# Moving the first use of GpSimd's maximum over partitions from behind the hidden layer into the set-up

## The chip, the core and the metric

The kernel runs on one core of one Trainium2 chip. The metric is the device time of one execution in microseconds (us). The kernel before took 564.13 us, the median of three runs (563.41, 564.13 and 564.31). One more execution was profiled; all rows below come from it.

## What is computed

The reference is a small language tower over 16 sequences of 256 tokens with width 256: an embedding of the tokens, a block with linear attention and a hidden layer, and a gated feed-forward with 8-bit fake quantisation. Only the last part matters here, above all its two activation quantisations, each of which needs one maximum over all values of a tensor:

```python
def _act_fake_quant(x, clip_factor):
    scale = jax.nn.sigmoid(clip_factor) * jnp.max(jnp.abs(x)) / QMAX
    return jnp.clip(_ste_round(x / scale), -QMAX - 1.0, QMAX) * scale
...
xq = _act_fake_quant(x, clip_x[0])
gate = jnp.einsum('bsh,ih->bsi', xq, _weight_fake_quant(w_gate))
up = jnp.einsum('bsh,ih->bsi', xq, _weight_fake_quant(w_up))
h = _act_fake_quant(jax.nn.silu(gate) * up, clip_down[0])
return jnp.einsum('bsi,hi->bsh', h, _weight_fake_quant(w_down))
```

## The kernel before

Each engine has its own instruction stream, written out by hand, and the streams meet at semaphores. GpSimd's stream (POOL in the profile) is printed below; `after(pool, name, n)` makes it wait until a semaphore has the count n. The stages follow each other:

- The set-up loads weights and tables, splits them and makes the position table. POOL fills a few buffers (L1450 to L1458), and then waits for the bias loads and for `setup_done` (L1459, L1460). Its next instruction is the addition L1466 of the first layer normalisation, which needs the statistics `ag1` of the vector engine (DVE).
- `both_layers` runs attention and the hidden layer over 16 sequences. POOL does parts of the layer normalisations and of the splits into two halves there, all of it with elementwise instructions.
- The maximum of |x| for the first quantisation is made without POOL's reduce: DVE reduces each partition into `qs[:, 0:1]` (L1353, semaphore `amax_all`), multiplies it onto a diagonal, TensorE (PE) spreads it over the partitions and DVE takes the maximum of the result (L1355 to L1359).
- Behind `both_layers` POOL nevertheless runs a `partition_all_reduce` (L1552) of `qs[:, 0:1]` into `qs[:, 11:12]`. No instruction reads `qs[:, 11:12]`, and no engine waits for its semaphore `reduce_ready`.
- The gated stage goes over eight chunks (NB = 8) of 512 rows. The scalar engine (ACT) scales and rounds a chunk (L918, `x3s`), and the rounding offset and the clipping follow: for chunk 0 on DVE (L1373, L1375), for chunks 1 to 7 on POOL (L1558, L1562, in `whole_pool`). PE transposes the result (L671), ACT copies it (L931, `xqT`), PE multiplies it by the gate and up weights in six column blocks i (L686), ACT takes silu of gate (L936), DVE multiplies it by up (L1380) and takes the largest of the product (L1366). The order is software-pipelined: the transposes of chunk t+1 stand in PE's stream ahead of block i = 4 of chunk t, and the copy L931 in ACT's stream ahead of the silu of that block. PE's loop begins like this, with s = t - 1; the first gap holds the transposes of chunk t, the second the products of block i of chunk s:

```python
for i in range(IC):
    if i == 4 and live(t, NB):
        after(pe, "xq", t + 1)
        ...
    if live(s, NB):
        ...
```

- At the end of the stage DVE reduces the chunk maxima (L1391, `pmax_all`), POOL reduces them over the partitions (L1568, `gpmax`), DVE makes the scale (L1393, L1394, `down_scale`), and the down stage follows: rounding on ACT and DVE, products on PE, scaling, the residual and the stores.

In the profile, pairs of `MODIFY_POOL_CONFIG` on POOL's queue are put down to lines of the kernel that hold no such call. They stand where POOL's work goes from elementwise instructions to `partition_all_reduce` or back, and one pair stands at the first elementwise instruction L1466.

Of the kernel before, what the change touches and what calls it, by code (L numbers as in the profile page):

```python
# [12 lines left out]
ABSMAX = bass.bass_isa.ReduceOp.absmax  # L13
ds = bass.ds

P = 128
# [12 lines left out]
def language_tower(nc, x, table, lev_emb, prec_emb, scale_w, freq_adj, comb_w, proj, wqkvT, woT, b_out,  # L29
# [24 lines left out]
    with ExitStack() as ctx:  # L54
        def sb(name, shape, dt):
            return ctx.enter_context(nc.sbuf_tensor(name, shape, dt))
# [3 lines left out]
        def sem(name):  # L60
            if name not in names:
                names[name] = ctx.enter_context(nc.semaphore(name))
            return names[name]

        def after(eng, name, count):

            if not (isinstance(count, int) and count <= 0):
                eng.wait_ge(sem(name), count)
# [96 lines left out]
        qs = sb("qs", [P, 16], F32)  # L165
# [249 lines left out]
        def _(pe):  # L415
# [13 lines left out]
            def job_bank(t, u, name):  # L429

                back, step = JOB_NAMES.index(name) - 4, t
                while True:
                    if back < 0:
                        back += len(JOBS)
                        step = step - 1
                    if isinstance(step, int) and step < 0:
                        break
                    _, lag, signal, per, nth = JOBS[back]
                    s = step - lag
                    if live(s, B):  # L440
                        after(pe, signal, s * per + nth)
                        break
                    back -= 4
                return bank_of(u, name)
# [1004 lines left out]
        def _(pool):  # L1449
# [4 lines left out]
            for dst, value in [part for i in range(2) for part in ((v_f[i][:, :, :, HD:HV], 1.0), (v_f[i][:, :, :, HV:PD], 0.0))] + [  # L1454
                    (kv_hl[0], 0.0), (kv_hl[1], 0.0), (ones_row[:, :], 1.0)]:
                after(pool, "const_parts", done)
                pool.memset(dst, value).then_inc(sem("const_parts"), 1)
                done += 1  # L1458
            pool.wait_ge(sem("bias_in"), 80)  # L1459
            pool.wait_ge(sem("setup_done"), 1)  # L1460

# [86 lines left out]

            both_layers(pool, attention_pool, hidden_pool)

            pool.wait_ge(sem("amax_all"), 1)
            pool.partition_all_reduce(qs[:, 11:12], qs[:, 0:1], P, ABSMAX).then_inc(sem("reduce_ready"), 1)  # L1552

            def whole_pool(t, u):

# [61 lines left out]
```

## Time and profile before

| | |
|---|---|
| median of 3 runs | 564.13 us (563.41 to 564.31) |
| the profiled execution | 563.78 us |
| its span, first to last instruction | 561.9 us, so 1.88 us lie around it |
| PE busy | 472.0 us (84%) |
| DVE busy | 475.7 us (85%) |
| ACT busy | 391.1 us (70%) |
| POOL busy | 279.5 us (50%) |
| mean granted TensorE clock | 0.972 |

PE and DVE are both busy for 84 to 85% of the span, but in different stages: a share over the whole span says little about one place. All times of the rows are in us from the start of the span unless they are marked ns. In a row in order of time the first number is the start, the second the duration, and the bracket tells how long the engine sat idle ahead of it and what released it; "issue" means that the profile shows nothing that it waited for.

### The profile page before, as it was taken

The page shows a single profiled execution, that of the slowest core. Times are in us where ns is not written, and L with a number is a line of the kernel's source. Part 1 is how long each engine was busy: PE and PEld are TensorE (multiplying, and loading weights), DVE is VectorE, ACT ScalarE, POOL GpSimd, SP SyncE. Part 2 cuts the span into 40 slices and gives each one's busy share as a digit, 9 for nine tenths or more (in the row PEclk, how much of TensorE's full clock was granted, in tenths as well). Part 3 has the DMA queues.
Part 4 walks back from the last instruction along what each step waited for, and adds up shares of the span by engine and source line. Part 5 has one row for each costly group of instructions (what it writes and reads, how often), then busy time and mean ns, then how long its engine had stood idle before and what let it go on. Part 6 is the DMA issues. An engine that isn't in the chain of part 4 may idle for free. (4 is left out here: it accounts for less than half of the span.)

```text
span 561.9 us, 15553 instructions
## 1 busy us (share of the span) xinstructions
PE 472.0 (84%) x5932; PEld 375.9 (67%) x5932; DVE 475.7 (85%) x1001; ACT 391.1 (70%) x602; POOL 279.5 (50%) x334
## 2 busy tenths in 40 slices
PE   0036999999999999979889999999999647887686
PEld 0025787888888888768778988988998522332343
DVE  7845799989999999975677999998888838999997
ACT  1627887888888888767545787685576456885893
POOL 2012458888887888887463454453543304442000
PEclk9999899999999999998999999999999959999799
DMA  5350000000001100000032000100000000000134
GB/s 137 78 179 28 20 22 22 21 20 19 19 26 24 54 8 2 2 22 22 0 108 99 36 20 20 39 20 20 20 20 1 2 1 1 0 0 0 38 113 149
DMA packets 17457, 20.09 MB, mean 36 GB/s; under 512 B 2389, under 2 KB 14466, under 8 KB 17410
## 3 DMA queue, kind: packets, MB, share of 16 engines
q1 hardware_dynamic: 17410, 19.46, 11.3%
q8 instruction: 30, 0.49, 0.4%
q14 instruction: 17, 0.14, 0.1%
HBM read 11.05 MB, written 4.21 MB: 27 GB/s over the span
## 5 line engine op out<-in xcount | busy, mean ns | idle before, releaser
L1139 DVE SCALAR_TENSOR_TENSOR work<-work,bank 128x1024 f32<-128x1024 f32 x64 | 76.5, 1215 | 18.0 <-ACT work L764 16.2
L419 PE MATMUL bank<-work,hid_w 128*128 128x256 f16 x768 | 86.5, 273 | 2.4 <-DVE work L1322 1.5
L866 ACT ACTIVATE work<-bank,b_c 128x256 f32<-128x256 f32 x128 | 52.4, 468 | 49.6 <-PE bank L419 49.6
L419 PE MATMUL bank<-hid_w,work 128*128 128x256 f16 x768 | 86.3, 273 | 0.0
L419 PEld LDWEIGHTS bank<-work,hid_w 128*128 128x128 f16 x768 | 74.7, 98 | 12.1 <-DVE work L1322 2.5
L419 PEld LDWEIGHTS bank<-hid_w,work 128*128 128x128 f16 x768 | 75.2, 98 | 8.5
L1477 POOL TENSOR_TENSOR rstd<-veps,mhalf 128x2 f32<-128x2 f32 x64 | 54.2, 847 | 38.7 <-DVE veps L1286 18.5
L764 ACT ACTIVATE work<-bank,cols 128x1024 f32<-128x1024 f32 x32 | 33.9, 1110 | 31.7 <-PE bank L536 31.7
L1254 DVE TENSOR_TENSOR work<-work 128x1024 f16<-128x1024 f32 x32 | 47.5, 1484 | 9.5 <-ACT work L871 9.4
L419 PE MATMUL bank<-work,wqkv_hl 128*128 128x256 f16 x384 | 49.7, 282 | 4.9 <-DVE work L1160 4.9
L1547 POOL TENSOR_TENSOR work<-work,b_r 128x512 f32<-128x512 f32 x16 | 21.3, 1334 | 60.9 <-DVE work L1333 60.9
L419 PEld LDWEIGHTS bank<-work,wqkv_hl 128*128 128x128 f16 x384 | 37.5, 101 | 15.5 <-DVE work L1160 5.3
L1520 POOL TENSOR_TENSOR work<-work 128x1024 f16<-128x1024 f32 x16 | 34.1, 2134 | 19.5 <-ACT work L770 19.5
L1380 DVE SCALAR_TENSOR_TENSOR work<-bank,gscale,wqkv_hl 128x512 f32 (+3 forms) x48 | 32.9, 698 | 8.3 <-ACT wqkv_hl L936 8.3
L704 PE MATMUL bank<-wdT,x_all 128*128 128x256 bf16 (+1 forms) x192 | 28.7, 285 | 12.0 <-DVE x_all L1411 7.1
L936 ACT ACTIVATE wqkv_hl<-bank,gscale 128x512 f32<-128x512 f32 (+1 forms) x48 | 30.3, 652 | 11.5 <-PE bank L686 11.4
L502 PE MATMUL bank<-tab_hl,work 128*128 128x256 f16 x128 | 21.1, 292 | 17.5 <-DVE work L1132 17.5
L770 ACT ACTIVATE work<-work 128x1024 f16<-128x1024 f32 x32 | 34.5, 1077 | 1.1 <-DVE work L1139 1.1
L756 ACT ACTIVATE work<-bank,cols 128x1024 f32<-128x1024 f32 x32 | 33.9, 1110 | 1.2 <-PE bank L491 0.8
L871 ACT ACTIVATE work<-work 128x1024 f16<-128x1024 f32 x32 | 33.8, 1057 | 1.0
L686 PE MATMUL bank<-hid_w,wgT 128*128 128x512 bf16 (+1 forms) x112 | 28.3, 364 | 6.4 <-DVE work L1380 4.9
L1466 POOL TENSOR_TENSOR veps<-mv,eps_ln 128x2 f32<-128x2 f32 x32 | 6.5, 202 | 54.4 <-DVE mv L1207 52.6
(216 smaller groups left out, 1135.8 us busy)
## 6 DMA issues: line engine op xcount, KB each, us to landing
work<-x_all SPq DMA_DIRECT2D x16, 256.0 KB, 2.3
out_h<-x_all SPq DMA_DIRECT2D x7, 512.0 KB, 2.9
tokb<-in_x SPq DMA_DIRECT2D x16, 128.0 KB
tokb<-in_x SPq DMA_DIRECT2D x16, 122.0 KB
x_all<-in_w1T SPq DMA_DIRECT2D x1, 1024.0 KB, 5.0
x_all<-in_w2T SPq DMA_DIRECT2D x1, 1024.0 KB, 7.6
h_all<-in_wqkvT SPq DMA_DIRECT2D x1, 768.0 KB, 7.8
work<-in_w_down SPq DMA_DIRECT2D x1, 704.0 KB, 6.8
```

What stands on the lines that cost most here:

```text
L419: mm = pe.matmul(dst, lhs[a], rhs[b], start=first and n == 0, stop=last and n == 2)
L756: A(kfeat[u][k].rearrange("p a n -> p (a n)"), bank2[k][:, :], ACT.Exp, bias=cols[:, 5:6]).then_inc(sem("kexp"), 1)
L764: A(feat[2 + k].rearrange("p a n -> p (a n)"), bank2[k][:, :], ACT.Exp, bias=cols[:, 5:6]).then_inc(sem("qexp"), 1)
L770: A(qf[0][:, 4 * k:4 * k + 4, :], feat[2 + k], ACT.Copy).then_inc(sem("qf_hi"), 1)
L866: A(hid[k][:, g, :], bank2[k][:, g * S:(g + 1) * S], ACT.Gelu, scale=1.0 / WEIGHT_UP, bias=b1_c[:, c:c + 1]).then_inc(sem("gelu"), 1)
L871: A(hid_hl[w][0][:, 4 * k:4 * k + 4, :], hid[k], ACT.Copy).then_inc(sem("hid_hi"), 1)
L936: A(silu[:, i % SILUS, 0:n], gated_banks(i)[0][:, 0:n], ACT.Silu, scale=gscale[:, 0, i:i + 1]).then_inc(sem("silu"), 1)
L1139: STT(out=f, in0=f, scalar=1.0, in1=bank2[k][:, :], op0=ALU.min, op1=ALU.max).then_inc(sem(name), 1)
L1254: TT(hid_hl[w][1][:, 4 * k:4 * k + 4, :], hid[k], hid_hl[w][0][:, 4 * k:4 * k + 4, :], ALU.subtract).then_inc(sem("hid_lo"), 1)
L1380: STT(out=work[:, ds(s * PW + i * BT, n)], in0=gated_banks(i)[1][:, 0:n], scalar=gscale[:, 1, i:i + 1], in1=silu[:, i % SILUS, 0:n], op0=A ...
L1477: pool.tensor_tensor(rstd[:, (n - 1) % 2, :], veps[:, (n - 1) % 2, :], mhalf[:, :], ALU.pow).then_inc(sem(f"rstd{n}"), 1)
L1520: pool.tensor_tensor(qf[1][:, 4:8, :], feat[3], qf[0][:, 4:8, :], ALU.subtract).then_inc(sem("qf_lo1"), 1)
```

## The change

One instruction is taken out behind the two layers, with its wait for `amax_all`, and three are put into the set-up behind the constant fills: a fill of `qs[:, 10:11]` with zero, a wait for it, and a `partition_all_reduce` of that column into `qs[:, 11:12]`. As before nothing reads `qs[:, 11:12]`. The reduce that the result needs (L1568) and every other stream are as they were. The line numbers behind the first hunk rise by three, and behind the second by one.

```diff
@@ -1456,6 +1456,9 @@
                 after(pool, "const_parts", done)
                 pool.memset(dst, value).then_inc(sem("const_parts"), 1)
                 done += 1
+            pool.memset(qs[:, 10:11], 0.0).then_inc(sem("reduce_ready"), 1)
+            pool.wait_ge(sem("reduce_ready"), 1)
+            pool.partition_all_reduce(qs[:, 11:12], qs[:, 10:11], P, ABSMAX).then_inc(sem("reduce_ready"), 1)
             pool.wait_ge(sem("bias_in"), 80)
             pool.wait_ge(sem("setup_done"), 1)
 
@@ -1548,8 +1551,6 @@
 
             both_layers(pool, attention_pool, hidden_pool)
 
-            pool.wait_ge(sem("amax_all"), 1)
-            pool.partition_all_reduce(qs[:, 11:12], qs[:, 0:1], P, ABSMAX).then_inc(sem("reduce_ready"), 1)
 
             def whole_pool(t, u):
 
```

## Rows read from the trace of the kernel before

**Rows 1.** Instructions of single lines: count, ns (min/median/max), first and last start.
```profile
L1466 POOLq MODIFY_POOL_CONFIG  x2: 11/11/11, 4.3 to 4.3; - x2
...
L1552 POOLq MODIFY_POOL_CONFIG  x2: 11/11/11, 449.4 to 449.5; - x2
L1552 POOL PARTITION_ALL_REDUCE qs<-qs x1: 1074/1074/1074, 455.2 to 455.2; - x1
...
L1558 POOL TENSOR_TENSOR hid_w<-hid_w,cols x7: 1883/1892/1893, 463.8 to 505.6; 128x1024 f32<-128x1024 f32 x7
L1558 POOLq MODIFY_POOL_CONFIG  x2: 83/83/83, 456.0 to 456.1; - x2
...
L1568 POOLq MODIFY_POOL_CONFIG  x2: 11/11/11, 508.9 to 508.9; - x2
L1568 POOL PARTITION_ALL_REDUCE qs<-qs x1: 412/412/412, 521.1 to 521.1; - x1
```

**Rows 2.** Waits of POOL, one line of them: total us, times, longest.
```profile
POOL qs L1568 <- DVE qs L1391: 12.5, 1, 12.5
```

**Rows 3.** POOL in order of time: its first addition, chunk 1 and chunk 2.
```profile
36.44 0.37 POOL L1466 TENSOR_TENSOR veps<-mv,eps_ln 128x2 f32<-128x2 f32 x1 [32.15 <-DVE mv L1207]
...
463.77 1.88 POOL L1558 TENSOR_TENSOR hid_w<-hid_w,cols 128x1024 f32<-128x1024 f32 x1 [7.45 <-issue]
465.75 1.04 POOL L1562 TENSOR_SCALAR hid_w<-hid_w 128x1024 bf16<-128x1024 f32 x1
...
470.68 1.89 POOL L1558 TENSOR_TENSOR hid_w<-hid_w,cols 128x1024 f32<-128x1024 f32 x1 [3.89 <-ACT hid_w L918]
```

**Rows 4.** ACT in order of time: first normalisation, start of the gated stage.
```profile
38.42 1.09 ACT L830 ACTIVATE work<-h_all,nmr,rstd 128x256 f32<-128x256 f32 x2 [3.40 <-POOL nmr L1471]
...
458.40 1.23 ACT L918 ACTIVATE hid_w<-x_all,cols,qs 128x1024 f32<-128x1024 f32 x1
...
463.92 0.69 ACT L936 ACTIVATE wqkv_hl<-bank,gscale 128x512 f32<-128x512 f32 x1 [0.18 <-PE bank L686]
467.50 1.02 ACT L931 ACTIVATE hid_w<-bank 128x1024 bf16<-128x1024 bf16 x1 [2.89 <-PE bank L671]
...
469.35 1.25 ACT L918 ACTIVATE hid_w<-x_all,cols,qs 128x1024 f32<-128x1024 f32 x1
```

**Rows 5.** PE in order of time, around the transposes of chunk 1.
```profile
463.29 0.59 PE L686 MATMUL bank<-hid_w,wuT 128*128 128x512 bf16 x2
466.85 0.62 PE L671 MATMUL bank<-identb,hid_w 128*128 128x128 bf16 x8 [2.96 <-POOL hid_w L1562]
```

**Rows 6.** DVE in order of time: products of chunk 0, end of the stage.
```profile
465.43 0.74 DVE L1380 SCALAR_TENSOR_TENSOR work<-bank,gscale,wqkv_hl 128x512 f32<-128x512 f32 x1
466.08 0.68 DVE L1366 TENSOR_REDUCE pmax<-work 128x1 f32<-128x512 f32 x1
469.14 0.75 DVE L1380 SCALAR_TENSOR_TENSOR work<-bank,gscale,wqkv_hl 128x512 f32<-128x512 f32 x1 [2.38 <-ACT wqkv_hl L936]
...
520.78 0.20 DVE L1391 TENSOR_REDUCE qs<-pmax 128x1 f32<-128x48 f32 x1
```

**Rows 7.** Stretches of the gated stage: length, busy us and instructions per engine, clock, DMA.
```profile
469.14:476.15 7.01, 6.17 (x38) 2.36 (x37) 7.01 (x12) 5.73 (x9) 2.93 (x2) 1.00 0.00 0
...
497.10:504.10 7.00, 6.11 (x37) 2.35 (x36) 7.00 (x13) 5.74 (x9) 2.93 (x2) 1.00 0.00 0
```

**Rows 8.** Stretches of the set-up, same columns (PE, PEld, DVE, ACT, POOL, clock, DMA).
```profile
4.30:12.00 7.70, 0.00 (x0) 0.00 (x0) 6.31 (x16) 0.21 (x1) 0.00 (x0) 1.00 0.66 160
12.00:20.00 8.00, 1.22 (x2) 0.49 (x2) 7.79 (x23) 4.98 (x6) 0.00 (x0) 1.00 0.72 146
20.00:30.80 10.80, 0.00 (x0) 0.00 (x0) 7.72 (x22) 4.40 (x7) 0.00 (x0) 1.00 0.09 28
30.80:36.30 5.50, 2.72 (x12) 1.65 (x12) 3.34 (x9) 0.60 (x1) 0.00 (x0) 1.00 0.80 260
```

**Rows 9.** DMA queues in the stretch 449.4 to 455.2, whole answer's only queue.
```profile
q14 instruction: 1, 0.01, 0.6%
```

## The prediction

> **What bounds the kernel now.** I read the whole page first, then every place where POOL changes its library, then the stage around the removed instruction, engine by engine. The page's shares alone don't help: PE and DVE are equally busy, each in its own stages.
>
> The views of single lines show where libraries are changed: a `MODIFY_POOL_CONFIG` pair stands at L1466, L1552, L1558 and L1568 [rows 1]. So POOL's elementwise code and its maximum over partitions are not resident together: the pair at L1558 brings the elementwise code back. The reader is to see in these rows that the kernel changes library four times, and that a load issued early can't last until L1568, because elementwise work lies between.
>
> The removed instruction L1552 costs POOL three things: from its pair at 449.4 to its start at 455.2 go 5.8 us, it runs 1.07 us, and from the pair back at 456.0 to 456.1 to the first L1558 at 463.8 go 7.6 us [rows 1]. In order of time 7.45 us of idle stand ahead of that L1558 without a releaser [rows 3]. Not all of it is the reload: its input, the second L918 on ACT, ended at 458.40 + 1.23 = 459.63 [rows 4]. The next L1558 starts 0.08 us behind its L918 (469.35 + 1.25 = 470.60, start 470.68) [rows 3, 4]. Without a reload the first would start at 459.71, so the reload holds it up by 463.77 - 459.71 = 4.06 us.
>
> Who waits for that? PE's transposes of chunk 1 stand idle for 2.96 us until L1562 ends at 465.75 + 1.04 = 466.79 [rows 3, 5]. ACT's copy L931 waits for them, the silu of block 4 stands behind that copy, and DVE waits 2.38 us for this silu ahead of the product at 469.14 [rows 4, 6]. From there DVE is the bound: in a chunk of 7.01 us it is busy for 7.01, in a later one of 7.00 for 7.00, while PE is busy for 6.1 to 6.2 and POOL for 2.93 [rows 7]. So what DVE loses in chunk 0 isn't made good in chunks 1 to 7, and what it gains there is not lost again: it reaches the end of the stage, `pmax_all` at 520.78 + 0.20 = 520.98 [rows 6].
>
> **The removed instruction.** POOL goes straight from the last power of the layers to whole_pool with the elementwise code resident. The first L1558 starts at 459.71 and L1562 ends after 1.88 + 0.10 + 1.04 = 3.02 us, at 462.73 (the 0.10 is the gap between the two: 463.77 + 1.88 to 465.75) [rows 3]. What is late next is PE: it ends block 3 of chunk 0 at 463.29 + 0.59 = 463.88 [rows 5], 1.15 us behind POOL, so POOL is off the path here. The transposes run 0.62 us, to 464.50. ACT ends the silu of block 3 at 463.92 + 0.69 = 464.61 [rows 4], copies for 1.02 us to 465.63 and takes the silu of block 4 in 0.69, to 466.32. DVE ends its reduction at 466.08 + 0.68 = 466.76 [rows 6]. So the silu is there 0.44 us before DVE is free, and the whole wait of 2.38 us goes, no more. I take 2.4. The other ends are 0 (DVE's place taken by another wait) and 2.96 (PE's wait, if DVE's rows hide a further overlap). The dropped wait for `amax_all` has nothing else behind it, since POOL's queue behind it holds only whole_pool.
>
> **The added instructions.** The set-up has the fills done by 4.3, where the L1466 pair is issued already before the change [rows 1]. New in this place: a fill of one column, which I bound by the first small addition, 0.37 us [rows 3], and nothing below; a load of 5.8 us; the reduce, 1.07 us. Then the elementwise code must come back, 7.6 us at most as read at L1558 (the pair at L1466, which was there before, does this now). That is 0.37 + 5.8 + 1.07 + 7.6 = 14.84 us, from 4.3 to 19.1. Queued behind it on POOL is L1466, released by DVE's statistics; it starts at 36.44 after 32.15 us of idle [rows 3]. So 17.3 us of idle cover is left, and the cost is 0. If that cover were gone, each us would count fully: ACT idles 3.40 us for POOL's result ahead of its first normalisation [rows 4], and the rest of the attention follows from there. No other engine waits for POOL between the fills and L1466. The added instructions issue no DMA of the kernel, and SP's queue doesn't move.
>
> The dummy reduce moves ahead of all of POOL's work in both layers. Its load is undone before L1466, so L1568 needs a load of its own, as it does now: the pair at 508.9, the reduce at 521.1, idle 12.5 us for DVE [rows 1, 2]. All of that moves 2.4 us earlier: POOL ends near 506.2, a load of 5.8 us ends near 512.4, and `pmax_all` comes at 518.6. The cover is 6.2 us, so the cost is 0. The number of loads falls from four to three.
>
> A load in the set-up could also disturb the set-up's transfers. In the stretch of the late load one packet of 0.01 MB moved [rows 9], so I take 0 and keep 0.5 us in the range.
>
> **The sum.** The profiled execution took 563.78 us: 563.78 - 2.38 + 0 + 0 = 561.4 us, a span of 559.5 and 1.88 around it. That execution is 0.35 us below the median of 564.13; taken from the median the sum would be 561.7. I keep 561.4.
>
> **The rivals.**
>
> *The set-up's loads are stretched (slower).* The place is POOL between 4.3 and L1466. The late loads that I priced from had idle DMA engines; in the set-up the engines are busy for 0.66 of the time until 12, 0.72 until 20, 0.09 until 30.8 and 0.80 until 36.3 [rows 8]. If a load goes through these engines and gets only what is left, 0.34 x 7.7 + 0.28 x 8 = 4.9 us of the 14.8 are done by 20, the rest takes 9.9 / 0.91 = 10.9, and all is done at 30.9: still hidden. If it stands completely while the engines are busy, nothing is done by 20, 9.8 us by 30.8, and the last 5.0 us at 0.2 take 25, to 55.8. L1466 would then be 19.4 us late, and the time 561.4 + 19.4 = 580.8. It decides from a lateness of 2.4 us on, loads that end at 38.8. For it: these busy shares. Against it: the single packet of [rows 9], and that the pair at L1466 already loads there without delay. Chance 0.05.
>
> The Trainium skill, GPSIMD Engine Reference, section Terminology, says that `ModifyPoolConfig` fetches a kernel library by DMA into instruction memory at run time, which would make this rival possible. By that rule the transfer should show among the DMA packets of the late load; the row of 0.01 MB doesn't show a library of any size, so the trace supports the rule only in that time passes.
>
> *The first L1558 stays late (no change).* Its wait has no named releaser [rows 3]; if it came from the pause of POOL or from code of the loop rather than from the library, the change wouldn't do what it says, and the time stays at 563.8. For it: nothing in the trace separates the two. Against it: the pair stands right ahead of it, and L1466 started without such a wait after a pause of 32 us [rows 3]. Chance 0.10.
>
> *The last reduce gets dearer.* L1552 ran 1.07 us and L1568, the second call, 0.41 [rows 1]. If the call 60 us earlier is what makes the second short, L1568 takes 1.07 again, on the path: 561.4 + 0.66 = 562.1. Against it: the elementwise library is loaded between the two calls, before and after. Chance 0.07.
>
> **How the numbers follow.** The forecast, everything hidden, keeps 0.78. A measurement of this kernel can tell about 0.2%, 1.1 us, from no change. Forecast and dear reduce are both faster by more than that: 0.85. The late L1558 is no change, 0.10. The stretched load is slower, 0.05. The range starts from the forecast: 2.96 instead of 2.38 and a run 0.37 lower (563.41 against 563.78) give 560.4; 562.1 with a disturbed set-up of 0.5 and the scatter upward give about 562.9. It leaves out no change and the stretched load, 0.15.
>
> **What would show it.** Right: pairs at the new reduce near 4.5, at L1469 near 11.6 and at the last reduce near 506, and none at the first subtraction of whole_pool; this starts near 459.7 directly behind L918; DVE's 2.38 us ahead of the product of block 4 is gone; chunks still take 7.0 us; L1469 still starts near 36.4; the last reduce still waits for DVE and takes 0.41. Wrong: POOL's first addition later than 36.4 with no wait for DVE; a wait without releaser left ahead of the first subtraction; a new DVE wait of about 2 us in chunk 0, for ACT or PE; a last reduce that starts later than 0.2 us behind `pmax_all`.

## The result, and the profile after the change

| | before | after |
|---|---|---|
| median of 22 runs each | 563.86 us (562.40 to 565.91) | 562.61 us (561.10 to 563.63) |
| the profiled execution | 563.78 us | 562.22 us |
| its span | 561.9 us | 560.4 us |
| mean granted TensorE clock | 0.972 | 0.963 |

The ratio of after to before is 0.9977, with a 95% interval from 0.9968 to 0.9986. The kernel became faster by 563.86 - 562.61 = 1.25 us. The forecast was 2.4 us: the direction held, and about half of the gain is missing. The rest of this document looks for that half.

First the library changes. The view of single lines shows, for the changed kernel, the count, the ns (minimum, median, maximum) and the first and last start:

```profile
L1461 POOLq MODIFY_POOL_CONFIG  x2: 11/11/11, 4.3 to 4.4; - x2
L1461 POOL PARTITION_ALL_REDUCE qs<-qs x1: 600/600/600, 4.5 to 4.5; - x1
...
L1469 POOLq MODIFY_POOL_CONFIG  x2: 83/83/83, 4.9 to 5.0; - x2
...
L1569 POOLq MODIFY_POOL_CONFIG  x2: 11/11/11, 507.5 to 507.5; - x2
L1569 POOL PARTITION_ALL_REDUCE qs<-qs x1: 414/414/414, 519.7 to 519.7; - x1
```

The four pairs of [rows 1] have become three, and none stands at the first subtraction of `whole_pool` any more (L1558 before, L1559 now). The surprise is in the set-up: the reduce starts at 4.5, at once behind its pair at 4.3 to 4.4. It waits for no load.

POOL in order of time (start, duration, and in brackets the idle time ahead with its releaser):

```profile
36.43 0.37 POOL L1469 TENSOR_TENSOR veps<-mv,eps_ln 128x2 f32<-128x2 f32 x1 [31.36 <-DVE mv L1207]
...
460.15 1.90 POOL L1559 TENSOR_TENSOR hid_w<-hid_w,cols 128x1024 f32<-128x1024 f32 x1 [10.48 <-ACT hid_w L918]
462.14 1.04 POOL L1563 TENSOR_SCALAR hid_w<-hid_w 128x1024 bf16<-128x1024 f32 x1
```

The first subtraction of the gated stage now has a releaser, ACT's L918; in [rows 3] it was 7.45 us of idle without one. The first addition of the layers starts at 36.43, as before (36.44 in [rows 3]). PE around the transposes of chunk 1:

```profile
464.83 0.60 PE L686 MATMUL bank<-hid_w,wuT 128*128 128x512 bf16 x2
465.26 0.61 PE L671 MATMUL bank<-identb,hid_w 128*128 128x128 bf16 x8
```

POOL has its chunk ready at 462.14 + 1.04 = 463.18, and PE comes to the transposes at 465.26 without idling. The 2.96 us of [rows 5] are gone and POOL is off the path. DVE in order of time:

```profile
451.64 0.17 DVE L1353 TENSOR_REDUCE qs<-amax 128x1 f32<-128x16 f32 x1
...
465.07 0.75 DVE L1380 SCALAR_TENSOR_TENSOR work<-bank,gscale,wqkv_hl 128x512 f32<-128x512 f32 x1 [0.36 <-ACT wqkv_hl L936]
...
466.33 0.74 DVE L1380 SCALAR_TENSOR_TENSOR work<-bank,gscale,wqkv_hl 128x512 f32<-128x512 f32 x1
...
467.68 0.75 DVE L1380 SCALAR_TENSOR_TENSOR work<-bank,gscale,wqkv_hl 128x512 f32<-128x512 f32 x1
...
519.35 0.20 DVE L1391 TENSOR_REDUCE qs<-pmax 128x1 f32<-128x48 f32 x1
```

The 2.38 us ahead of the product of block 4 [rows 6] are gone: it starts at 467.68 with no wait. The chunk that begins there, as a stretch by engine, and four stretches of 1 us ahead of it (length; busy us and instructions of PE, PEld, DVE, ACT, POOL; granted clock; DMA):

```profile
462.00:463.00 1.00, 1.00 (x4) 0.42 (x3) 0.46 (x1) 0.36 (x1) 0.91 (x2) 0.50 0.00 0
463.00:464.00 1.00, 1.00 (x4) 0.30 (x2) 0.64 (x1) 0.33 (x1) 0.18 (x1) 0.50 0.00 0
464.00:465.00 1.00, 1.00 (x4) 0.40 (x3) 0.70 (x2) 0.65 (x1) 0.00 (x0) 0.65 0.00 0
465.00:466.00 1.00, 1.00 (x12) 0.71 (x11) 0.93 (x2) 0.57 (x2) 0.00 (x0) 1.00 0.00 0
...
467.68:474.70 7.02, 6.00 (x36) 2.35 (x36) 7.02 (x13) 5.74 (x9) 2.94 (x2) 1.00 0.01 2
```

The chunk takes 7.02 us and DVE is busy for all of it, as in [rows 7]. And the last reduce, in the waits of POOL (total us, times, longest):

```profile
POOL qs L1569 <- DVE qs L1391: 12.5, 1, 12.5
```

It waits for DVE for 12.5 us, as in [rows 2], and then takes 0.41 us.

Apart from the set-up's two pairs, every place that the prediction named looks as it said, though the end of the stage comes later than forecast: the last pair stands at 507.5 instead of near 506, and `pmax_all` ends at 519.55 instead of 518.6. To find the missing part I measure the stretch that the removed instruction lies in: from the start of L1353, which makes `amax_all`, to the start of L1391, which makes `pmax_all`. In the two profiled executions it is 520.78 - 451.20 = 69.58 us before and 519.35 - 451.64 = 67.71 after. That is 1.87 us, not 2.38, and the runs show only 1.25.

### The profile page after: what moved, and what is told of

Read it like the earlier page. It is cut to its first block and busy times, and to the rows that moved or that the text cites. A ratio compares the mean times of both kernels' runs of the same rounds, so it can differ in the third digit from the quotient of the medians.

```text
span 560.4 us, 15547 instructions
## 1 busy us (share of the span) xinstructions
PE 472.5 (84%) x5927; PEld 376.3 (67%) x5932; DVE 476.4 (85%) x1001; ACT 391.4 (70%) x602; POOL 279.1 (50%) x335
## 5 line engine op out<-in xcount | busy, mean ns | idle before, releaser
L936 ACT ACTIVATE wqkv_hl<-bank,gscale 128x512 f32<-128x512 f32 (+1 forms) x48 | 30.3, 653 | 12.6 <-PE bank L686 12.5
```

What stands on the lines that cost most here:

```text
L936: A(silu[:, i % SILUS, 0:n], gated_banks(i)[0][:, 0:n], ACT.Silu, scale=gscale[:, 0, i:i + 1]).then_inc(sem("silu"), 1)
```

## The experiments

Three theories of the missing half stood against each other, here called A, B and C (an expectation may use a letter for something else, and then says for what). A: the removed loads are worth only what was measured, as TensorE's lower clock in the gated stage eats the rest of the 2.4 us. B: the instruction is worth the whole 2.4 us, and the set-up takes about 1 us of it back. C: the mechanism is right, but the 2.38 us come from one execution whose loads were long, and the usual price is lower. Beside them stood a rival from the prediction, that the first subtraction is late for another reason than the library.

### Only the removal

```diff
-            pool.wait_ge(sem("amax_all"), 1)
-            pool.partition_all_reduce(qs[:, 11:12], qs[:, 0:1], P, ABSMAX).then_inc(sem("reduce_ready"), 1)
```

The set-up stays as it was before. Nothing reads the result of the instruction, so nothing of the computation is left out. It was run in two batches.

> The kernel before without L1551 and L1552 and with nothing in the set-up, so GpSimd loads its maximum once, at the last reduce. Theory A (the 1.25 us of gain that were measured are what the removed loads are worth, the rest of the forecast 2.4 us was eaten in the gated stage by TensorE's lower clock): the same as the changed kernel, ratio to before 0.9977 within 0.001, so about 562.6. Theory B (the new instructions in the set-up cost about 1.1 us and eat the rest): the full 2.4 us, ratio 0.9957, about 561.5. Both expect the first subtraction of whole_pool directly behind its L918.

> The kernel without L1552 and with nothing in the set-up, once more, beside the two below. If the set-up instructions cost nothing: as the changed kernel, within 0.001 of its ratio. If they cost 0.6 to 1.2 us: 0.001 to 0.002 below it.

Measured: 562.15 us beside 563.31, ratio 0.9967 [0.9954, 0.9980]; in the second batch 561.38 beside 563.63, ratio 0.9958 [0.9944, 0.9973]. The mean ratio of 0.99625 is 2.1 us. DVE of the first batch, in order of time:

```profile
466.78 0.74 DVE L1380 SCALAR_TENSOR_TENSOR work<-bank,gscale,wqkv_hl 128x512 f32<-128x512 f32 x1
...
518.27 0.20 DVE L1391 TENSOR_REDUCE qs<-pmax 128x1 f32<-128x48 f32 x1
```

With L1353 at 451.31 the stretch is 518.27 - 451.31 = 66.96 us. The first ratio lies between what A and B expected. The removal alone has a lower ratio in both batches than the change as a whole (0.9977 in its own batches, and 0.9977 again beside the second one, reported below). The intervals overlap, but this points to a cost of the added instructions.

### Only the addition

The set-up instructions are added and L1552 is kept, with a column of its own to write into.

```diff
+            pool.memset(qs[:, 10:11], 0.0).then_inc(sem("reduce_ready"), 1)
+            pool.wait_ge(sem("reduce_ready"), 1)
+            pool.partition_all_reduce(qs[:, 11:12], qs[:, 10:11], P, ABSMAX).then_inc(sem("reduce_ready"), 1)
...
-            pool.partition_all_reduce(qs[:, 11:12], qs[:, 0:1], P, ABSMAX).then_inc(sem("reduce_ready"), 1)
+            pool.partition_all_reduce(qs[:, 13:14], qs[:, 0:1], P, ABSMAX).then_inc(sem("reduce_ready"), 1)
```

> The kernel before with the three set-up instructions added and L1552 kept. Theory A: the set-up is covered, so no change, ratio 1.000 within 0.001. Theory B: the set-up costs about 1.1 us, ratio 1.002. Both expect the first L1558 late by 4.1 us, as before.

> The kernel with the set-up instructions and L1552 kept, once more. If the set-up instructions cost nothing and the 1.0022 of the first time was scatter of the clock's phases: 1.000 within 0.001. If they cost 0.6 to 1.2 us: 1.001 to 1.002 again.

Measured: 564.79 us, ratio 1.0022 [1.0009, 1.0034]; in the second batch 564.40, ratio 1.0008 [0.9994, 1.0021]. The mean is 1.0015, or 0.8 us slower. One interval excludes no change and the other doesn't. Two more comparisons bear on it: in the second batch the whole change has 0.9977 beside 0.9958 for the removal alone, and in the first the next kernel, which has the set-up instructions too, has 0.9981 beside 0.9967. So four comparisons put the added instructions at 0.0008 to 0.0022, 0.5 to 1.2 us. None is clear of noise by much, but all have the same sign. Where does it enter? The trace of ACT, in order of time, shows one place: L732, which waits for the 768 KB of attention weights.

```profile
15.02 1.48 ACT L732 ACTIVATE wqkv_hl<-h_all 128x1536 f16<-128x1536 f32 x1 [6.27 <-DMA h_all<-in_wqkvT]
```

In the seven executions of kernels without the added instructions this line starts at 14.62 to 14.72, mean 14.67. In six with them it starts at 14.65, 14.87, 14.88, 14.92, 15.02 and 15.12, mean 14.91. (The seventh with them, which starts with another library, is the next experiment.) The end of the set-up chain, L1068, moves alike, from a mean of 30.68 to 30.92. That is 0.24 us. What sits between L1068 and L1353 varies by more than a microsecond from execution to execution (420.5 to 421.7 us without the instructions, 420.3 to 422.6 with them), so whether the rest of the 0.8 us is real can't be read from these traces.

### The set-up's reduce without its library

```diff
             pool.partition_all_reduce(qs[:, 7:8], qs[:, 6:7], P, ABSMAX).then_inc(sem("gpmax"), 1)
+            pool.wait_ge(sem("reduce_ready"), 2)
+            pool.tensor_tensor(qs[:, 13:14], qs[:, 11:12], qs[:, 10:11], ALU.add).then_inc(sem("reduce_ready"), 1)
```

This is the changed kernel with one elementwise instruction behind its last reduce. It asks why the set-up's reduce had no load to wait for. If the reduce's library was left from the execution before, this leaves the elementwise one instead.

> The changed kernel with one tiny elementwise addition on GpSimd behind the last reduce, so that an execution ends with the elementwise library resident instead of the reduce's. If the reduce in the set-up started 0.1 us behind its pair because its library was still there from the execution before, it now starts 5 to 15 us behind the pair (5.8 if the busy DMA engines of the set-up don't matter, 10 to 15 if they do), and the time stays that of the changed kernel (562.6, ratio 0.9977), as GpSimd's next work is due at 36.4. If a load in the set-up is simply free, it still starts within 0.2 us. If the set-up's traffic stretches the loads beyond 36.4, the first addition starts late and the time is above 565.

Measured: 562.23 us, ratio 0.9981 [0.9969, 0.9993]. POOL in order of time:

```profile
12.12 0.91 POOL L1461 PARTITION_ALL_REDUCE qs<-qs  x1 [7.80 <-issue]
36.19 0.37 POOL L1469 TENSOR_TENSOR veps<-mv,eps_ln 128x2 f32<-128x2 f32 x1 [23.16 <-DVE mv L1207]
```

Now the reduce waits 7.80 us for its load, and the time is that of the changed kernel. So a library stays resident from one execution to the next, and a full load in the set-up is hidden: the first addition still waits for DVE and starts at 36.19. The 23.16 us of idle ahead of it hold the load back to the elementwise code too, whose pair stands at 13.0; with the 6.5 to 7.5 us that this load takes elsewhere (an estimate from the table below) about 16 us of cover are left. L732 starts at 14.41 here, earlier than anywhere else:

```profile
14.41 1.48 ACT L732 ACTIVATE wqkv_hl<-h_all 128x1536 f16<-128x1536 f32 x1 [5.78 <-DMA h_all<-in_wqkvT]
```

So when a load begins does go with when this transfer lands: later with the elementwise pair at 4.9 instead of 4.3, earlier with the reduce's pair at 4.5 and the elementwise pair at 13.0. The reason for this was not tried.

### The swap of libraries twice

```diff
             pool.partition_all_reduce(qs[:, 11:12], qs[:, 0:1], P, ABSMAX).then_inc(sem("reduce_ready"), 1)
+            pool.wait_ge(sem("reduce_ready"), 1)
+            pool.tensor_tensor(qs[:, 13:14], qs[:, 11:12], qs[:, 11:12], ALU.add).then_inc(sem("reduce_ready"), 1)
+            pool.wait_ge(sem("reduce_ready"), 2)
+            pool.partition_all_reduce(qs[:, 14:15], qs[:, 13:14], P, ABSMAX).then_inc(sem("reduce_ready"), 1)
```

> The kernel before with a second change of libraries behind L1552: a tiny elementwise addition and one more maximum. Theory A (the loads are what holds the first subtraction up, and the gated stage behind it is bound by DVE): POOL is held up by 7.6 + 0.3 + 5.8 + 1.1 = 14.8 us more, the first L1558 starts near 478.6, and all of it counts: about 578.5. The rival that the first L1558 waits for something else than the library: unchanged, 563.9. A rival in which later chunks make good part of it: in between, with chunks shorter than 7.0 us.

Measured: 578.89 us, ratio 1.0275 [1.0244, 1.0306]. POOL in order of time, and then DVE's first wait behind it:

```profile
455.73 1.10 POOL L1552 PARTITION_ALL_REDUCE qs<-qs  x1 [6.00 <-issue]
463.35 0.18 POOL L1554 TENSOR_TENSOR qs<-qs 128x1 f32<-128x1 f32 x1 [6.52 <-issue]
469.81 0.41 POOL L1556 PARTITION_ALL_REDUCE qs<-qs  x1 [6.28 <-issue]
477.48 1.88 POOL L1562 TENSOR_TENSOR hid_w<-hid_w,cols 128x1024 f32<-128x1024 f32 x1 [7.26 <-issue]
```

```profile
484.06 0.75 DVE L1380 SCALAR_TENSOR_TENSOR work<-bank,gscale,wqkv_hl 128x512 f32<-128x512 f32 x1 [16.33 <-ACT wqkv_hl L936]
```

Even an addition of one column waits 6.52 us when it follows a reduce. The idle time without a releaser belongs to the library, not to the loop of whole_pool or its pause. And each further load lands on the path. The forecast of 578.5 was met in part by luck: counted from L1353, the first subtraction moved by (477.48 - 451.71) - (463.77 - 451.20) = 13.2 us and not by 14.8, and the rest came from behind it, where 6.58 us instead of 5.37 pass until the product of block 4. PE's work there runs at a granted clock of 0.50.

### The same two kernels, profiled again

One more profiled execution of the kernel before, twice, and of the changed kernel, with no edit; the changed kernel once more in the later batch.

> The kernel before once more, for a second profiled execution. Theory C (the load at L1558 does not always take the 7.5 us of the first profile, and with a load of 6.3 to 6.5 us the wait that was forecast to go is 1.3 us instead of 2.4): the gap ahead of the first L1558 is between 6.3 and 7.5 us, and DVE's wait ahead of the product of block 4 follows it, between 1.2 and 2.4 us. Theory A (the load is always the same and only the clock eats the gain): 7.45 and 2.4 us as in the first profile, wherever TensorE's clock rises.

> The kernel before a third time, with the same two expectations as for the second look: 6.3 to 7.5 us and 1.2 to 2.4 us by theory C, always 7.45 and 2.4 by theory A.

> The changed kernel once more. From the reduction L1353 to the reduction L1391 it took 67.71 us in its first profile, where TensorE's clock rose 13.0 us behind L1353, and 66.96 us in the two variants whose clock rose 11.3 us behind it; before it was 69.58. Theory A: this stretch takes 66.9 to 67.8 us and follows the place of the rise, 67.7 if it comes 13 us behind L1353 and 67.0 if it comes 11 us behind it. If the set-up takes the gain (theory B), the first addition L1469 starts later than 36.7.

> The changed kernel beside the two above. If the set-up instructions cost nothing: the ratio of the kernel without any reduce but the last, within 0.001. Otherwise 0.001 to 0.002 above that. In its trace the stretch from L1353 to L1391 takes 66.9 to 67.8 us.

The first three took 563.95, 563.65 and 562.14 us. The changed kernel's later batch gave 562.74, ratio 0.9977 [0.9964, 0.9990]. The first of the kernel before, POOL and then DVE in order of time:

```profile
463.50 1.88 POOL L1558 TENSOR_TENSOR hid_w<-hid_w,cols 128x1024 f32<-128x1024 f32 x1 [6.46 <-issue]
```

```profile
452.38 0.17 DVE L1353 TENSOR_REDUCE qs<-amax 128x1 f32<-128x16 f32 x1
...
468.87 0.75 DVE L1380 SCALAR_TENSOR_TENSOR work<-bank,gscale,wqkv_hl 128x512 f32<-128x512 f32 x1 [0.93 <-ACT wqkv_hl L936]
...
520.52 0.20 DVE L1391 TENSOR_REDUCE qs<-pmax 128x1 f32<-128x48 f32 x1
```

The same program, and DVE waits 0.93 us where the row that I predicted from had 2.38; in the third execution it waits 0.85. Both lie below the 1.2 to 2.4 that theory C expected. The load back took 6.46 us here and 7.45 there. All executions that keep L1552 once, with PE's work unchanged, and with the two intervals of idle and the reduce between them, beside the stretch from L1353 to L1391:

| execution | load | reduce | load back | sum | stretch | stretch less sum |
|---|---|---|---|---|---|---|
| before, as predicted from | 6.03 | 1.07 | 7.45 | 14.55 | 69.58 | 55.03 |
| before, second execution | 5.87 | 0.77 | 6.46 | 13.10 | 68.14 | 55.04 |
| before, third execution | 5.91 | 0.76 | 6.83 | 13.50 | 68.57 | 55.07 |
| only the addition | 5.81 | 0.83 | 6.47 | 13.11 | 68.17 | 55.06 |
| only the addition, again | 6.06 | 1.03 | 6.46 | 13.55 | 68.59 | 55.04 |

The last column is constant within 0.04 us: each microsecond of the three is a microsecond of the stretch, and the execution that I predicted from had the largest sum. The mean stretch is 68.61. Without L1552 the six executions have 67.71, 66.96, 66.96, 66.96, 67.10 and 66.96, mean 67.11. So by these traces the removal is worth 68.61 - 67.11 = 1.50 us. With so few executions and this scatter, a 95% interval for the difference is about 0.8 to 2.2 us.

The execution that I predicted from was not long as a whole: its 563.78 us lie beside a median of 563.86. Its L1353 only came early, at 451.20, against 452.38 and 451.37 in the other two of that kernel, so its whole time gave no sign of the long loads.

One of the six is not at 66.96: the profiled execution of the changed kernel, by 0.75 us. Its stretches above show the granted clock at 0.50, the lower of the two levels (1.2 GHz), until past 464, over 12 us behind L1353. The same two stretches in the second execution of the changed kernel, whose L1353 starts at 451.62:

```profile
462.00:463.00 1.00, 1.00 (x5) 0.43 (x4) 0.44 (x1) 0.39 (x1) 0.91 (x2) 0.77 0.00 0
463.00:464.00 1.00, 1.00 (x7) 0.46 (x5) 0.67 (x2) 0.81 (x2) 0.15 (x1) 1.00 0.00 0
```

Here the clock is at its full level (2.4 GHz) from 463 on and PE gets through seven matmuls where it got through four. While POOL's load was the late one, such a rise was hidden behind it: in the third execution of the kernel before the granted clock is 0.50 until 464 too, over 12 us behind its L1353 at 451.37, and its last column in the table is 55.07 like the others. Without the load it is on the path.

### PE kept busy ahead of the stage

```diff
+            def keep_busy(n):
+                for _ in range(n):
+                    pe.matmul(bank1[0][:, :], identh[:, :], wo_hl[:, 0].rearrange("p c n -> p (c n)"), start=True, stop=True)
+            keep_busy(28)
...
+            keep_busy(16)
```

Once into the changed kernel and once into the kernel before: 28 extra multiplications while PE waits for the first maximum (7.09 us of idle in the kernel before, ended by DVE's L1355), and 16 while it waits for the scale. Their results are thrown away, and the computation is the same. They are to keep the clock at its full level into the gated stage.

> The changed kernel with 28 and 16 additional multiplications on TensorE (128 x 128 by 512 columns, results thrown away) in its two idle gaps around the small one of the maximum, so that its clock is at full rate when the gated stage starts. They take about 6 us and 3.5 us at full rate and end ahead of the work that is due. Theory A (the lower clock in chunk 0 costs the changed kernel time, as nothing hides it any longer): the first silu comes 1.2 us earlier and the products of blocks 0 and 1 stand 1.25 instead of 1.65 us apart, about 1.6 us off the changed kernel, 561.0. Rival: the clock doesn't matter there, or falls all the same: no change against the changed kernel. Rival that ends slower: the clock falls during the additional work, this then runs up to 6 us past the time at which the next is due, and the kernel is slower than before.

> The kernel before with the same 28 and 16 additional multiplications on TensorE. Theory A (the load at L1558 hid TensorE's lower clock, so the clock costs time only once the load is gone): the first products of chunk 0 come earlier, but block 4 still waits for POOL, and the time is that of the kernel before, ratio 1.000 within 0.0015. Rival (the clock costs 1.7 us with or without the load): 0.9970, 562.2.

In the changed kernel: 560.82 us, ratio 0.9946 [0.9934, 0.9959]. That is the fastest version here and near the forecast of 561.0, another 0.0031 x 563.6 = 1.7 us below the change itself. In the kernel before: 564.75 us, ratio 1.0017 [1.0006, 1.0029], a little slower than without, and just outside the 1.000 within 0.0015 that was expected. The changed kernel, PE in order of time, and DVE:

```profile
454.01 3.62 PE L657 MATMUL bank<-wo_hl,identh 128*128 128x512 f16 x16
...
463.96 0.62 PE L676 MATMUL bank<-identb,hid_w 128*128 128x128 bf16 x8 [0.53 <-POOL hid_w L1568]
```

```profile
453.07 0.17 DVE L1358 TENSOR_REDUCE qs<-amax 128x1 f32<-128x16 f32 x1
...
517.90 0.20 DVE L1396 TENSOR_REDUCE qs<-pmax 128x1 f32<-128x48 f32 x1
```

The stretch is 517.90 - 453.07 = 64.83 us, against 66.96 without the extra work. PE now is ahead of POOL by 0.53 us. In the kernel before, PE is done with chunk 0 as early, and waits for POOL all the longer (PE, then DVE):

```profile
466.27 0.91 PE L676 MATMUL bank<-identb,hid_w 128*128 128x128 bf16 x8 [4.62 <-POOL hid_w L1567]
```

```profile
451.29 0.17 DVE L1358 TENSOR_REDUCE qs<-amax 128x1 f32<-128x16 f32 x1
...
469.64 0.75 DVE L1385 SCALAR_TENSOR_TENSOR work<-bank,gscale,wqkv_hl 128x512 f32<-128x512 f32 x1 [5.20 <-ACT wqkv_hl L941]
...
521.72 0.20 DVE L1396 TENSOR_REDUCE qs<-pmax 128x1 f32<-128x48 f32 x1
```

DVE's wait is 5.20 us. At the end of PE's idle the clock falls again, and the transposes take 0.91 us instead of 0.62. The stretch is 521.72 - 451.29 = 70.43 us; its two loads and its reduce sum to 6.04 + 0.76 + 7.08 = 13.88, which leaves 56.55, 1.5 us above the last column of the table. Between these two kernels the change is worth 0.0071 x 563.6 = 4.0 us, each compared with the kernel before in a batch of its own; the two stretches, of one execution each, differ by 70.43 - 64.83 = 5.6. So the price of the removed instruction isn't a property of the instruction: it is what its load exceeds the rest of chunk 0 by, and that rest shrinks when PE is at full clock (by 66.96 - 64.83 = 2.1 us). Here the price also holds about 1.5 us for the lower clock that PE works at once its long wait is over.

## Why the prediction was right in direction and wrong in size

- **That the first subtraction waits for the library: right.** It starts right behind L918 without L1552, and a second swap moves it by 13.2 us, counted from L1353. The rival "the first L1558 stays late" falls.
- **POOL, PE, ACT, DVE as the chain from there to the end: right.** PE doesn't wait for POOL any more, DVE's wait for block 4 is gone, and the chunks behind it take 7.0 us with DVE busy throughout.
- **"I take 2.4": a term that was sized too large.** It was read from a single execution whose two loads and reduce summed to 14.55 us. Over five executions they sum to 13.10 to 14.55, and the gain in the stretch is 1.50 us in the mean; the times of the removal alone say 2.1. The end point was not the miss: 69.58 - 2.38 = 67.20 was forecast for the stretch, and 67.11 is the mean. It was the starting point that was unusually long. I had bounded this term by 0 and 2.96 from other waits of the same execution, and by nothing from the scatter of the load itself, though the rows showed 5.8 us for one load and 7.6 for the other.
- **The clock: missed.** In one of six executions without the load a late rise of the granted clock took 0.75 us of the gain. In the kernel before it stands behind POOL's load. Over the six, that is 0.15 us in the mean (67.11 against 66.96), so A explains little of the missing half.
- **"The cost is 0" for the added instructions: the other term that was off, sized too small.** POOL's work there is hidden: the first addition of the layers still waits for DVE. But the elementwise load, which the set-up had already, begins 0.6 us later, and ACT's wait for the attention weights ends 0.24 us later in the mean; the four comparisons of times say 0.5 to 1.2 us with wide intervals. I kept 0.5 us for such a disturbance in the range and took 0 for the sum. The price of the set-up load was wrong too, in both directions (0.1 us with the library resident, 7.80 without, 5.8 forecast), at no cost to the time.
- **The account.** By the traces, 1.50 - 0.24 = 1.26 us. By the times of the halves, 2.1 - 0.8 = 1.3. Measured: 1.25. That both come so near is luck in part, as neither half is known to better than some 0.5 us. The two ways agree on the sum but not on the shares: by the traces most of the miss lies in the removal (C), by the times most of it lies in the set-up (B), and the intervals of the times alone would still allow 2.4 for the removal with a dearer set-up. That the load's length varies and lands on the path is shown by the table of sums; that it makes up most of the miss is not shown. Whether the set-up costs 0.24 or 0.8 us stays open.
- **The rivals.** The stretched set-up load fell as a danger to the path: a whole load among the set-up's transfers took 7.80 us, longer than the 5.81 to 6.06 behind the layers, and stayed hidden with about 16 us to spare. That the pair at L1466 "already loads there without delay" was no evidence: behind 32.15 us of wait for DVE a load of any length up to that would look the same. The dear last reduce fell: 0.41 us after the change and in every other execution.

The Trainium skill, GPSIMD Engine Reference, section Instruction dispatch, puts the load that the first call to a fresh library pays at about 6 us. The loads of the reduce behind the layers agree (5.81 to 6.06 in the table); the one among the set-up's transfers took 7.80; the way back to the elementwise code is dearer in the table (6.46 to 7.45), and a call whose library is resident pays none of it (0.1 us in the set-up). The section Terminology of the same page of the Trainium skill, on which the stretched load leaned, has the library come by DMA. In the stretch from 4 to 20 of the changed kernel all 3149 packets (2.40 MB) belong to the queue of the kernel's own transfers, so no run here shows that transfer; that a 768 KB transfer lands earlier or later with the place of the loads fits the rule without showing it.

## What to carry to other kernels

A cost that one row shows, above all one without a releaser, should be read from several executions before it goes into a sum. Here two more executions of the unchanged kernel gave 0.93 and 0.85 us in place of 2.38. What a removed stall gives back is its excess over the next limit, and that limit moves with TensorE's clock: the same change was worth 1.25 us as it stood and 4.0 us with PE kept busy. So keep PE busy and take out the load together (560.82 us); the first without the second made this kernel slower.

## What the runs showed that I had not expected

- A GpSimd library stays loaded between executions: the first reduce of the set-up started 0.1 us behind its pair, and 7.8 us behind it once the execution before had ended with elementwise work.
- The load back to the elementwise code is neither the same length each time (6.46 to 7.45 us in five executions of the same place) nor the same as the load of the reduce (5.81 to 6.06).
- With PE idle for 4.62 us, the granted clock fell from 1.00 to 0.50 within two stretches of 1 us, and the work put in to raise it was lost:

```profile
465.00:466.00 1.00, 0.00 (x0) 0.00 (x0) 0.00 (x0) 0.00 (x0) 0.90 (x2) 1.00 0.00 0
466.00:467.00 1.00, 0.73 (x9) 0.74 (x10) 0.00 (x0) 0.00 (x0) 0.21 (x1) 0.72 0.00 0
467.00:468.00 1.00, 1.00 (x5) 0.43 (x4) 0.00 (x0) 0.79 (x1) 0.00 (x0) 0.50 0.00 0
```

These are stretches of the kernel before with the extra multiplications, same columns as above. The kernel with two swaps fits this, though only one execution of it was profiled: its loads and short instructions sum to 6.00 + 1.10 + 6.52 + 0.18 + 6.28 + 0.41 + 7.26 = 27.75 us, with the constant 55.04 of the table 82.8, but its stretch from L1353 to L1391 is 536.13 - 451.71 = 84.4 us, and there PE's work from 480 to 485 runs at a granted clock of 0.50.
